# Four graph stages on one core: ScalarE takes the last stage's group ahead of the attention's closing normalisation, and GpSimd multiplies the softmax one slot earlier

## The chip, the cores and the metric

The kernel runs on one core of one Trainium2 chip. The time is the time on the device in microseconds (us), from launch to end. The core has five engines with a queue each, which work in order: TensorE (PE, matmuls; PEld is its weight load), VectorE (DVE), ScalarE (ACT), GpSimd (POOL) and SyncE (SP, which here only starts the DMAs). An engine waits at a semaphore until another one has counted it up.

## The reference

The input `x` holds 64 batches of 128 nodes by 128 features. Four graph layers follow one another, each with a residual and a layer norm:

```python
x = _layernorm(x + _L0_gnn_ref(x, adj, ...))         # two graph convolutions, then LSTMs of 1 to 4 steps
x = _layernorm(x + _L1_gnn_ref(x, adj, ...))         # convolution, two linear layers with batch norm
x = _layernorm(x + _L2_gnn_ref(x, W_lin, W_val, a, W_out, adj, src, dst))
x = _layernorm(x + _L3_gnn_ref(x, adj, adj, W1, W2, W3))
```

The two that matter here:

```python
def _L2_gnn_ref(H, W_lin, W_val, a, W_out, A0, src, dst):      # attention over 256 edges, 4 heads
    e = einsum(leaky_relu(Xq[:, src] + Xq[:, dst], 0.2), a) + log(A0[src, dst] + 1e-8)
    ex = exp(e - segment_max(e, src)[src])
    attn = ex / segment_sum(ex, src)[src]
    return segment_sum(attn * Xv[:, dst], src) @ W_out.T

def _L3_gnn_ref(x, adj, S, W1, W2, W3):                        # three convolutions with adj * S
    h = relu(adj2 @ (x @ W1)); h = relu(adj2 @ (h @ W2)); return adj2 @ (h @ W3)
```

## The kernel before

The 64 batches stay in SBUF as the tile `X`, in 16 groups of 4 batches (512 columns). The function `l2_l3` computes layers L2 and L3 in one loop of 56 slots. The order of work on an engine is the order in which its part of the function is written: in each slot every engine issues its pieces for several groups, each piece some slots behind the one before it. Slots 0 to 21 hold the attention's first half (projections, edge scores); with `j = i - 19`, slots 19 to 37 hold its second half, and from slot 37 on (`i >= L3`) each slot also holds one slot of L3. The slots 37 and 38 thus have both.

**The second half of the attention, for group g.** PE takes the edges' values (L1134, L1135), DVE multiplies them by the attention weights (L1262, tile `e_av`, semaphore `weighed`), PE sums them onto the nodes (L1158, semaphore `spread`), ACT copies that from PSUM to `e_y` (L1212), PE multiplies by W_out (L118 on `e_y`, semaphore `out`). DVE adds the result to `X` (L1306, semaphore `added2`) and takes the statistics (L1270, L980); POOL makes 1/root of the variance in two small instructions (`root_rows`, L988 and L990); DVE makes the bias `e_below` (L1319); ACT at last normalises the four batches in place (L1217, four instructions), one slot after DVE's L1319. That is the closing normalisation, and PE's first product of L3 for group g waits for its semaphore `m.normed`.

**The softmax** is done once for each half k of the groups, with its steps spread over slots from SOFT[k], which is 14 and 22. In slot SOFT[k]+3 DVE runs a scan (L1246) and the reciprocal of the sums (L1249, tile `s_top`), ahead of the statistics of that slot. POOL multiplies `se` by `s_top` (L1075), and PE transposes the product in slot SOFT[k]+4 (L1166), at the end of its slot. In slot SOFT[k]+5 DVE copies the weights to `attn` (L1252).

**L3** has five products per group: (0) adj2 on `X` (L118 on `adj,X`), (1) by W1 in two parts (`f_ax` as weights), (2) adj2 again in two parts (L1392), (3) by W2 in four parts (`f_a1`, 512 columns) and (4) by W3 (L1402), then the last adj2 product. Products (3) and (4) run one slot behind, the last one two. Each result leaves PSUM either by ACT alone (relu, L1439, tiles `f_h`) or as a high part by ACT (L124) and a low part by DVE (L131), which waits for the high part. So the first thing in L3 is a chain: PE product (0), ACT `f_ax`, DVE `f_ax`, PE product (1). The tables that set this order:

```python
BEHIND = (0, 0, 0, 1, 1)
ORDER = [(0, 0), (3, 0), LAST, (3, 1), (1, 0), (1, 1), (3, 2), (3, 3), (2, 0), (2, 1), NEXT, (4, 0)]
```

In the first L3 slot only (0, 0), (1, 0), (1, 1), (2, 0) and (2, 1) exist. DVE works an L3 slot at the start of its slot, PE at the end, and ACT does so after the closing normalisation.

Of the kernel before, what the change touches and what calls it, by code (L numbers as in the profile page):

```python
# [91 lines left out]
def live(i, behind):  # L92

    return 0 <= i - behind < NG


def wait(eng, sem, value):

    if value > 0:
        eng.wait_ge(sem, value)  # L100


def group4(ap):

    return [ap[:, b * 128:(b + 1) * 128] for b in range(GB)]
# [16 lines left out]
def take_hi(nc, out, psum, func=ACT.Copy):  # L122

    return nc.scalar.activation(out, psum, func)  # L124
# [859 lines left out]
def root_rows(nc, pool, mv, power, g, gathered, guarded, ready):  # L984

    pool.wait_ge(gathered, g + 1)
    var = mv[:, g * GB:(g + 1) * GB, 1]
    nc.gpsimd.tensor_scalar(var, var, EPS_NORM, None, ALU.add).then_inc(guarded, 1)  # L988
    pool.wait_ge(guarded, g + 1)
    nc.gpsimd.tensor_tensor(var, var, power[:, :], ALU.pow).then_inc(ready, 1)  # L990


def l2_l3(nc, m, out):


    with ExitStack() as ctx:
# [41 lines left out]
        SOFT = (NG // 2 + 6, NG + 6)  # L1038

        l3_tensor, l3_scalar, l3_vector, l3_gpsimd, l3_sync, L3_DEPTH = l3(nc, m, ctx, out, added2)  # L1040
        L3 = FIRST + NG + 2
# [3 lines left out]
        with nc.Block() as block:  # L1045
            @block.sync
            def _(sp):
                l3_sync(sp)

            @block.gpsimd  # L1050
            def _(pool):
                def normalise(g):
                    x2 = X[:, g, :].rearrange("p (b d) -> p b d", b=GB)
                    mean, rstd = [mv[:, g * GB:(g + 1) * GB, k].unsqueeze(2).broadcast_to([128, GB, D]) for k in range(2)]
                    root_rows(nc, pool, mv, power, g, gathered, guarded, ready)
                    if g in ON_ACT:
                        return
                    nc.gpsimd.tensor_tensor(x2, x2, mean, ALU.subtract).then_inc(centred, 1)
                    pool.wait_ge(centred, g + 1 - len([n for n in ON_ACT if n < g]))
                    pool.wait_ge(ready, g + 1)  # L1060
                    nc.gpsimd.tensor_tensor(x2, x2, rstd, ALU.mult).then_inc(normed, 1)

                nc.gpsimd.memset(power[:, :], -0.5).then_inc(made, 1)
                pool.wait_ge(made, 1)
                for i in range(SLOTS):
                    j = i - FIRST
                    for k in range(2):
                        if i == SOFT[k] + 1:

                            pool.wait_ge(soft, 5 * k + 3)  # L1070
                            nc.gpsimd.tensor_tensor(se[:, k, :], se[:, k, :], top[:, :], ALU.subtract).then_inc(lowered, 1)
                        if i == SOFT[k] + 4:

                            pool.wait_ge(shared, 3 * k + 2)
                            nc.gpsimd.tensor_tensor(se[:, k, :], se[:, k, :], top[:, :], ALU.mult).then_inc(shared, 1)  # L1075
                    if live(i, 1):
                        normalise(i - 1)
                    if live(j, 2):
                        root_rows(nc, pool, m.mv, power, j - 2, gathered2, guarded2, ready2)
                    if i >= L3:  # L1080
                        l3_gpsimd(pool, i - L3)
# [92 lines left out]
            @block.scalar  # L1174
            def _(act):
                def slot(i, parity):
                    u = (parity + 1) % 2
                    j = i - FIRST
                    if live(i, 0):

                        wait(act, back, i - 1)
                        nc.scalar.activation(z[:, parity, :], pre2[:, i, :], ACT.Identity, bias=m.bn2[:, 1:2],
                                             scale=m.bn2[:, 0:1]).then_inc(scaled, 1)
                    if i - 2 in ON_ACT:
                        g = i - 2
                        act.wait_ge(lowered_a, ON_ACT.index(g) + 1)
                        for b, x in enumerate(group4(X[:, g, :])):
                            n = g * GB + b
                            last = nc.scalar.activation(x, x, ACT.Identity, bias=below[:, n:n + 1], scale=mv[:, n, 1:2])
                        last.then_inc(normed_a, 1)  # L1190
                    if live(i, 6):
                        act.wait_ge(summed, i - 5)

                        wait(act, scored, i - 7)
                        nc.scalar.activation(lz[:, parity, :, :], sums, ACT.Prelu, alpha=SLOPE).then_inc(leaked, 1)
                    if live(i, 3):
                        act.wait_ge(turned, i - 2)
                        take_hi(nc, xt[:, u, HI, :], ps[:, 0, :]).then_inc(thi, 1)
                    if live(i, 4):
                        act.wait_ge(qv, i - 3)  # L1200
                        take_hi(nc, V[:, HI, i - 4, :, :], qvp[:, :, V_, :]).then_inc(qvhi, 1)

                        take_hi(nc, q[:, parity, HI, :, :], qvp[:, :, Q_, :]).then_inc(qvhi, 1)
                    for k in range(2):
                        if i == SOFT[k] + 2:
                            act.wait_ge(lowered, k + 1)
                            nc.scalar.activation(se[:, k, :], se[:, k, :], ACT.Exp).then_inc(raised, 1)
                    if live(j, 1):

                        act.wait_ge(spread, j)  # L1210
                        wait(act, out_, j - 1)
                        nc.scalar.activation(y[:, :], ps[:, SUM_BANK, :], ACT.Copy).then_inc(copied, 1)  # L1212
                    if live(j, 4):
                        g = j - 4
                        act.wait_ge(shifted, g + 1)
                        for b, x in enumerate(group4(X[:, g, :])):
                            last = nc.scalar.activation(x, x, ACT.Identity, bias=below[:, g * GB + b:g * GB + b + 1],  # L1217
                                                        scale=m.mv[:, g * GB + b, 1:2])
                        last.then_inc(m.normed, 1)
                    if i >= L3:  # L1220
                        l3_scalar(act, i - L3)
                for i in range(SLOTS):
                    slot(i, i % 2)

# [296 lines left out]
```

## Time and profile before

| what | value |
|---|---|
| median of 3 runs | 858.91 us (858.69 to 859.82) |
| the profiled execution | 859.65 us, of which the span is 857.9 us |
| mean granted TensorE clock | 0.955 |
| busy: PE, DVE, ACT, POOL | 765.2, 545.6, 451.6, 210.4 us |
| second half of the attention, about | 557 to 616 us of the span |
| L3 | 615 to the end |

The span is the time between the first and the last instruction; 1.75 us of the execution lie around it. The profiled execution was 0.74 us over the median of the others. The granted clock is TensorE's, as a share of 2.4 GHz: 1.00 is 2.4 and 0.50 is 1.2 GHz. In rows of the timeline the first number is the start in us, the second the time that the instruction (or a group of them) took, and a bracket tells how long the engine had been idle before it and what released it.

### The profile page before, as it was taken

How to read it: one execution, taken by the hardware profiler on the slowest of the kernel's cores; microseconds unless marked ns; L12 is line 12 of the kernel's file. 1: busy time of each engine (PE TensorE's matmuls, PEld its weight loads, DVE VectorE, ACT ScalarE, POOL GpSimd, SP SyncE). 2: the span in 40 equal slices, each digit the busy share in tenths (PEclk: the TensorE clock that was granted, in tenths of full speed). 3: DMA queues.
4: the chain of work that ended last, by engine and by line, in shares of the span. 5: the costliest groups of instructions: out<-in, count | busy, mean ns of one | idle time of the engine just before them, and what ended most of it. 6: DMA issues, size and time to landing. Idle time of an engine off the chain costs nothing. (4 is left out here: it accounts for less than half of the span.)

```text
span 857.9 us, 12485 instructions
## 1 busy us (share of the span) xinstructions
PE 765.2 (89%) x4589; PEld 644.0 (75%) x4589; DVE 545.6 (64%) x1371; ACT 451.6 (53%) x796; POOL 210.4 (25%) x341
## 2 busy tenths in 40 slices
PE   2999988999999999488596799899799999999995
PEld 1899766889998888355332677688688999999994
DVE  4466698777777676699676678598613434343433
ACT  1233786676777556255575576545544444434441
POOL 1033353221110010766101477233301010101011
PEclk9799999999999999699997899999989999999998
DMA  4321700000000000000000000000000000000001
GB/s 154 93 76 42 219 6 1 1 0 1 2 1 1 0 1 1 0 1 0 1 0 0 1 2 1 1 2 2 1 1 1 26 13 26 13 25 13 25 13 50
DMA packets 14909, 17.54 MB, mean 20 GB/s; under 512 B 1408, under 2 KB 10368, under 8 KB 14720
## 3 DMA queue, kind: packets, MB, share of 16 engines
q1 hardware_dynamic: 14848, 16.74, 6.5%
q8 instruction: 37, 0.61, 0.3%
q14 instruction: 24, 0.20, 0.1%
HBM read 12.54 MB, written 4.19 MB: 20 GB/s over the span
## 5 line engine op out<-in xcount | busy, mean ns | idle before, releaser
L686 ACT ACTIVATE gates<-ps,lbias 128x512 f32<-128x512 f32 (+1 forms) x252 | 145.9, 637 | 19.5 <-PE ps L112 13.7
L628 POOL TENSOR_TENSOR H<-hf,H 128x512 fp32r<-128x512 f32 (+1 forms) x36 | 55.3, 1535 | 205.3 <-DVE H L706 205.3
L110 PE MATMUL ps<-H,lstm 128*128 128x512 f32 (+1 forms) x252 | 94.9, 377 | 7.5 <-ACT gates L686 5.4
L112 PE MATMUL ps<-H,lstm 128*128 128x512 f32 (+1 forms) x252 | 93.9, 373 | 0.0
L111 PE MATMUL ps<-H,lstm 128*128 128x512 f32 (+1 forms) x252 | 93.5, 371 | 0.0
L1439 ACT ACTIVATE f_h<-ps 128x512 f32<-128x512 f32 x96 | 57.3, 597 | 67.6 <-PE ps L112 64.3
L699 DVE TENSOR_TENSOR hf<-gates,tanc 128x512 f32<-128x512 f32 (+1 forms) x72 | 59.9, 833 | 38.8 <-ACT tanc L675 31.1
L131 DVE TENSOR_TENSOR f_a<-ps,f_a 128x512 fp32r<-128x512 f32 x32 | 22.1, 692 | 88.3 <-ACT f_a L124 88.3
L675 ACT ACTIVATE tanc<-cell 128x512 f32<-128x512 f32 (+1 forms) x72 | 42.1, 585 | 59.1 <-DVE cell L732 55.8
L110 PEld LDWEIGHTS ps<-H,lstm 128*128 128x128 f32 x252 | 48.1, 191 | 19.3 <-ACT gates L686 7.0
L1402 PE MATMUL ps<-whole,f_h 128*128 128x128 f32 x512 | 59.9, 275 | 0.7 <-ACT f_h L1439 0.7
L1402 PEld LDWEIGHTS ps<-whole,f_h 128*128 128x128 f32 x512 | 58.5, 192 | 1.1 <-ACT f_h L1439 1.1
L988 POOL TENSOR_SCALAR f_mv<-f_mv 128x4 f32<-128x4 f32 x16 | 3.6, 227 | 214.1 <-DVE f_mv L980 214.1
L110 PE MATMUL ps<-hs,lstm 128*128 128x512 f32 (+1 forms) x144 | 52.1, 362 | 2.1 <-DVE hs L709 2.1
L112 PEld LDWEIGHTS ps<-H,lstm 128*128 128x128 f32 x252 | 48.0, 191 | 7.7
L111 PEld LDWEIGHTS ps<-H,lstm 128*128 128x128 f32 x252 | 48.3, 192 | 7.1
L110 PE MATMUL ps<-f_a,late 128*128 128x512 f32 x128 | 52.7, 411 | 0.0
L112 PE MATMUL ps<-hs,lstm 128*128 128x512 f32 (+1 forms) x144 | 51.6, 358 | 0.0
L111 PE MATMUL ps<-hs,lstm 128*128 128x512 f32 (+1 forms) x144 | 51.5, 357 | 0.0
L112 PE MATMUL ps<-f_a,late 128*128 128x512 f32 x128 | 50.3, 393 | 0.0
L111 PE MATMUL ps<-f_a,late 128*128 128x512 f32 x128 | 50.3, 393 | 0.0
L970 PE MATMUL ps<-c_hid,whole 128*128 128x512 f32 x64 | 31.0, 641 | 7.2 <-ACT c_hid L940 7.2
(224 smaller groups left out, 1848.3 us busy)
## 6 DMA issues: line engine op xcount, KB each, us to landing
xt<-in_xt SPq DMA_DIRECT2D x16, 256.0 KB, 2.7
out<-f_res SPq DMA_DIRECT2D x32, 128.0 KB, 1.9
lraw<-in_lstm_w SPq DMA_DIRECT2D x1, 2048.0 KB, 9.3
late_raw<-in_late_w SPq DMA_DIRECT2D x1, 768.0 KB, 4.2
whole<-in_whole_w SPq DMA_DIRECT2D x1, 576.0 KB, 4.1
gnn<-in_gnn_w SPq DMA_DIRECT2D x1, 192.0 KB, 2.3
row_i<-in_src SPq DMA_DIRECT2D x1, 128.0 KB, 4.1
row_i<-in_dst SPq DMA_DIRECT2D x1, 128.0 KB, 3.9
```

The lines of the kernel that those rows point to most:

```text
L110: nc.tensor.matmul(out, wh, xh, start=start, stop=False)
L111: nc.tensor.matmul(out, wh, xl, start=False, stop=False)
L112: return nc.tensor.matmul(out, wl, xh, start=False, stop=stop)
L131: return nc.vector.tensor_tensor(out, psum, f32(hi), ALU.subtract)
L628: nc.gpsimd.tensor_tensor(lo_, cols(c, hf[:, c.q, 0:c.n]), f32(hi_), ALU.subtract).then_inc(H_done, 1)
L675: nc.scalar.activation(tanc[:, c.q, 0:c.n], cell[:, c.q, 0:c.n], ACT.Tanh).then_inc(tanh_done, 1)
L686: nc.scalar.activation(gates[:, c.q, g, 0:c.n], ps[:, 4 * c.q + g, 0:c.n], ACT.Tanh if g == 2 else ACT.Sigmoid, bias=m.lbias[:, col:col + ...
L699: nc.vector.tensor_tensor(hf[:, q, 0:c.n], gates[:, q, 3, 0:c.n], tanc[:, q, 0:c.n], ALU.mult).then_inc(h_raw, 1)
L970: last = nc.tensor.matmul(ps[:, q, :], whole(m, "L1W2", t), hid[:, q, t, :], start=t == 0, stop=t == 1)
L988: nc.gpsimd.tensor_scalar(var, var, EPS_NORM, None, ALU.add).then_inc(guarded, 1)
L1402: last = nc.tensor.matmul(ob, h2[:, t, c], whole(m, "L3W3", t), start=t == 0, stop=t == 3)
L1439: nc.scalar.activation(BUF[s][:, k, :], ps[:, BANK[s][k], :], ACT.Relu).then_inc(hi[s], 1)
```

## The change

Two edits in `l2_l3`, no other. On ACT, `l3_scalar`, which is all of L3's work for the slot, stands ahead of the closing normalisation (L1217 before, L1219 now) in place of behind it. On POOL, the softmax's multiplication stands in slot SOFT[k]+3 in place of SOFT[k]+4. Both instructions keep their waits.

```diff
@@ -1069,7 +1069,7 @@
 
                             pool.wait_ge(soft, 5 * k + 3)
                             nc.gpsimd.tensor_tensor(se[:, k, :], se[:, k, :], top[:, :], ALU.subtract).then_inc(lowered, 1)
-                        if i == SOFT[k] + 4:
+                        if i == SOFT[k] + 3:
 
                             pool.wait_ge(shared, 3 * k + 2)
                             nc.gpsimd.tensor_tensor(se[:, k, :], se[:, k, :], top[:, :], ALU.mult).then_inc(shared, 1)
@@ -1210,6 +1210,8 @@
                         act.wait_ge(spread, j)
                         wait(act, out_, j - 1)
                         nc.scalar.activation(y[:, :], ps[:, SUM_BANK, :], ACT.Copy).then_inc(copied, 1)
+                    if i >= L3:
+                        l3_scalar(act, i - L3)
                     if live(j, 4):
                         g = j - 4
                         act.wait_ge(shifted, g + 1)
@@ -1217,8 +1219,6 @@
                             last = nc.scalar.activation(x, x, ACT.Identity, bias=below[:, g * GB + b:g * GB + b + 1],
                                                         scale=m.mv[:, g * GB + b, 1:2])
                         last.then_inc(m.normed, 1)
-                    if i >= L3:
-                        l3_scalar(act, i - L3)
                 for i in range(SLOTS):
                     slot(i, i % 2)
```

**ACT around slot 37**, before. The x12 are the closing normalisations of the groups 12, 13 and 14 (four instructions each), the x4 further down is that of group 15:

```order
L1217 ACTIVATE X<-X,e_below,mv 128x128 x4
L1212 ACTIVATE e_y<-ps 128x512
L1217 ACTIVATE X<-X,e_below,mv 128x128 x12
L124 ACTIVATE f_ax_5226<-ps 128x512
L1439 ACTIVATE f_h1_5227<-ps 128x512 x2
L124 ACTIVATE f_a1_5228<-ps 128x512 x2
L1217 ACTIVATE X<-X,e_below,mv 128x128 x4
L124 ACTIVATE f_ax_5226<-ps 128x512
```

The same place now, with the start of the second and the third L3 slot:

```order
L1219 ACTIVATE X<-X,e_below,mv 128x128 x8
L124 ACTIVATE f_ax_5226<-ps 128x512
L1439 ACTIVATE f_h1_5227<-ps 128x512 x2
L124 ACTIVATE f_a1_5228<-ps 128x512 x2
L1219 ACTIVATE X<-X,e_below,mv 128x128 x4
L124 ACTIVATE f_ax_5226<-ps 128x512
L1439 ACTIVATE f_h2_5229<-ps 128x512 x2
L1439 ACTIVATE f_h1_5227<-ps 128x512 x2
L1439 ACTIVATE f_h2_5229<-ps 128x512 x2
L124 ACTIVATE f_a1_5228<-ps 128x512 x2
L124 ACTIVATE f_s3_5230<-ps 128x512
L1219 ACTIVATE X<-X,e_below,mv 128x128 x4
```

Group 14's normalisation went from ahead of L3's first slot to behind it, and group 15's from ahead of the second slot to behind it.

**POOL around slots 25 and 26**, as a piece of the difference; the pair L988, L990 is `root_rows` of one group of the attention:

```order
 L988 TENSOR_SCALAR mv<-mv 128x4
 L990 TENSOR_TENSOR mv<-mv,d_power 128x4
-L988 TENSOR_SCALAR mv<-mv 128x4
-L990 TENSOR_TENSOR mv<-mv,d_power 128x4
 L1075 TENSOR_TENSOR se<-se,s_top 128x256
 L988 TENSOR_SCALAR mv<-mv 128x4
```

The pair of group 4 stood ahead of the multiplication (L1075) of the second softmax and now stands behind it. At the first softmax (slots 17 and 18) POOL has no other instruction in between, and its order there is the same as before; so it is on PE, DVE and SP everywhere.

## Rows read from the trace of the kernel before

**Rows 1.** The page: busy time by engine, and the granted clock in 40 slices.

```profile
PE 765.2 (89%) x4589; PEld 644.0 (75%) x4589; DVE 545.6 (64%) x1371; ACT 451.6 (53%) x796; POOL 210.4 (25%) x341
...
PEclk9799999999999999699997899999989999999998
```

**Rows 2.** Timeline at the end of the second softmax, slots 25 and 26.

```profile
576.13 1.75 DVE L1249 RECIPROCAL s_top<-s_top 128x256 f32<-128x256 f32 x1
...
578.04 0.13 DVE L1319 SCALAR_TENSOR_TENSOR e_below<-mv 128x4 f32<-128x4 f32 x1
...
578.21 0.23 POOL L988 TENSOR_SCALAR mv<-mv 128x4 f32<-128x4 f32 x1 [3.97 <-DVE mv L980]
...
578.52 1.04 POOL L990 TENSOR_TENSOR mv<-mv,d_power 128x4 f32<-128x4 f32 x1
578.69 0.68 DVE L1306 TENSOR_TENSOR X<-ps,X 128x512 f32<-128x512 f32 x1
...
579.53 0.73 POOL L1075 TENSOR_TENSOR se<-se,s_top 128x256 f32<-128x256 f32 x1
...
580.32 0.44 PE L1166 MATMUL ps<-ident,se 128*128 128x128 f32 x2 [2.08 <-POOL se L1075]
...
581.52 1.05 PE L118 MATMUL ps<-whole,e_y 128*128 128x128 f32 x8
```

**Rows 3.** Timeline in slot 23, where POOL subtracts beside DVE.

```profile
568.64 0.72 POOL L1071 TENSOR_TENSOR se<-se,s_top 128x256 f32<-128x256 f32 x1 [1.87 <-DVE s_top L1238]
568.75 0.63 DVE L1319 SCALAR_TENSOR_TENSOR e_below<-mv 128x4 f32<-128x4 f32 x1
```

**Rows 4.** Timeline in a steady slot after the softmax.

```profile
589.88 0.69 DVE L1306 TENSOR_TENSOR X<-ps,X 128x512 f32<-128x512 f32 x1 [0.51 <-PE ps L118]
```

**Rows 5.** Timeline from the attention into L3, slots 35 to 38.

```profile
613.96 3.17 ACT L1217 ACTIVATE X<-X,e_below,mv 128x128 f32<-128x128 f32 x8
...
615.11 1.06 PE L118 MATMUL ps<-adj,X 128*128 128x128 f32 x8
...
617.40 1.65 ACT L1217 ACTIVATE X<-X,e_below,mv 128x128 f32<-128x128 f32 x4 [0.28 <-DVE e_below L1319]
...
618.96 0.57 ACT L124 ACTIVATE f_ax<-ps 128x512 fp32r<-128x512 f32 x1
...
620.31 0.58 PE L110 MATMUL ps<-late,f_ax 128*128 128x256 f32 x1 [4.14 <-DVE f_ax L131]
...
623.28 0.60 ACT L1439 ACTIVATE f_h<-ps 128x512 f32<-128x512 f32 x1 [0.68 <-PE ps L112]
...
623.93 3.78 PE L1392 MATMUL ps<-adj,f_h 128*128 128x128 f32 x16 [0.69 <-ACT f_h L1439]
...
629.12 0.74 PE L110 MATMUL ps<-f_a,late 128*128 128x512 f32 x1
```

**Rows 6.** Timeline of the same work in the second and third L3 slot.

```profile
636.50 1.95 PE L1392 MATMUL ps<-adj,f_h 128*128 128x128 f32 x16
...
643.58 0.69 DVE L131 TENSOR_TENSOR f_ax<-ps,f_ax 128x512 fp32r<-128x512 f32 x1 [0.20 <-ACT f_ax L124]
...
646.25 0.28 PE L110 MATMUL ps<-late,f_ax 128*128 128x256 f32 x1
...
647.66 0.40 PE L110 MATMUL ps<-f_a,late 128*128 128x512 f32 x1
```

**Rows 7.** Windows round idle times of PE and after: stretch, length, busy by engine, PEclk.

```profile
87.00:89.00 2.00, 0.00 (x0) 0.00 (x0) 1.14 (x3) 0.60 (x1) 1.45 (x3) 1.00 0.00 0
89.00:91.00 2.00, 1.95 (x7) 1.64 (x8) 0.00 (x0) 1.98 (x3) 0.00 (x0) 0.84 0.43 111
...
580.30:584.00 3.70, 3.68 (x29) 3.52 (x30) 3.29 (x13) 0.10 (x1) 1.27 (x2) 1.00 0.00 0
616.20:620.30 4.10, 0.00 (x0) 0.00 (x0) 1.82 (x10) 3.05 (x8) 1.32 (x3) 0.89 0.00 0
...
629.00:630.00 1.00, 1.00 (x5) 0.87 (x5) 0.13 (x2) 0.83 (x3) 0.00 (x0) 0.67 0.00 0
```

## The prediction

> **What bounds the kernel now.** I read the page first, then the timeline at the two places that the diff touches, then windows for the clock. PE is busy for 89% of the span and the next engine, DVE, for 64% [rows 1], so the end is set by PE's work and by the few waits in which PE stands still. The reader should look in the timeline for the brackets behind PE rows. At the first place, the end of the second softmax, PE stands still for 2.08 us until POOL's product of `se` is there [rows 2]. At the second, the entry into L3, it stands still for 4.14 us until DVE's `f_ax` is there [rows 5]. Between the two the attention's slots are bound by PE: DVE waits for PE's W_out product, 0.51 us in the slot shown [rows 4]. After the entry, L3 has PE at work all the time. So what PE gains at either place should reach the end unless a later wait takes it back.
>
> The second idle time has a consequence. The row of windows from 616.20 to 620.30 has a mean clock of 0.89 while PE did nothing [rows 7]: the clock was full at first and 0.50 at the end. 0.11 times 4.10 us over the missing half gives 0.9 us of low clock, so it fell at about 619.4, 3.2 us after PE's last work. What follows shows half speed: the 16 matmuls of L1392 take 3.78 us, against 1.95 us in the next slot [rows 5, 6].
>
> **The softmax on POOL.** The reciprocal ends at 576.13 + 1.75 = 577.88. POOL then does `root_rows` of group 4, whose long part ends at 579.56, and only then the multiplication, 579.53 to 580.26; PE starts 0.06 later [rows 2]. Now the multiplication waits for the reciprocal alone. With less than 0.1 us from the semaphore to its start (PE needed 0.06), it runs from 577.96 to 578.69 and PE starts at 578.75 in place of 580.32. Gain on PE: 1.57 us, and 0.5 us of idle time are left.
>
> What is late next? The moved wait has `root_rows` of group 4 queued behind it on POOL: 0.73 us of multiplication, then 1.35 us from the start of L988 to the end of L990, so it ends at about 580.1. DVE's L1319, which wants it, comes at 581.08 at the end of slot 26, and ACT's normalisation after that. Cover 1.0 us, cost nothing. DVE is the other one. It has work without a gap here, and PE's next W_out product has to wait for DVE's add L1306, which ends at 578.69 + 0.68 = 579.37 [rows 2]. PE would come to it at 579.95 (581.52 less 1.57). That cover of 0.58 us is nearly used up by a contention: in slot 23 POOL's subtraction ran 568.64 to 569.36, and DVE's small L1319, started at 568.75, took 0.63 us in place of 0.13, which pushes what follows on DVE by 0.5 us [rows 3, 2]. The moved multiplication now meets the L1319 at 578.04 in just that way; before, it met only DVE work that reads PSUM. So the add ends at about 579.9 and the two are even. In the following slots DVE makes up 0.5 us on PE per slot, the time that it waited there [rows 4], so PE's cover grows again. I take 1.5 us of the 1.57 and keep 1.0 to 1.6 as bounds, the lower one for a DVE whose whole 0.5 us lands on the path.
>
> The Trainium skill states this contention as a rule (SBUF — State Buffer, section "SBUF: two separate sides"): DVE and GpSimd share a pair of ports under an exclusive lock, and a DVE instruction with two SBUF inputs waits until a GpSimd instruction that reads SBUF is over. The trace agrees: L1319 ended at 569.38, with POOL's end at 569.36 [rows 3]. By the rule DVE's cost is what the sum above already bounds.
>
> The first softmax (k = 0) brings nothing: POOL's order is the same there.
>
> **The entry into L3 on ACT.** PE ends product (0) of group 0 at 615.11 + 1.06 = 616.17. ACT ends the normalisations of the groups 12 and 13 at 617.13, waits for DVE's `e_below` of group 14, and normalises it from 617.40 on, and starts `f_ax` at 618.96. PE starts 1.35 us after ACT's `f_ax`, at 620.31 [rows 5]. Now `f_ax` follows group 13 directly. ACT's starts overlap the former end by 0.09 us (618.96 against 619.05), so it starts at 617.04, 1.92 us earlier. DVE is through with its slot by 617.40, as ACT's release there shows, and takes the low part at 617.64 without delay. PE starts at 618.39. Gain: 1.9 us, idle time left 2.2 us. Bounds 1.6 (the normalisation alone, if ACT's wait for `e_below` ahead of it were replaced by another) to 1.95.
>
> Where do the normalisations go? Four instructions take about 1.57 us net. Group 14's now stands after the high parts of product (2), at about 4.9 us after PE's restart; what queues behind it is `f_ax` of group 1, which PE wants only after the parts (3, 0) and (3, 1). These are 12 matmuls at some 0.235 us, 2.8 us; ACT and DVE need 0.6 + 0.7 us after the normalisation, so about 0.7 us of cover is left. Group 15's stands after ACT's part of (4, 0). In the third L3 slot DVE's `f_ax` ended at 643.58 + 0.69 = 644.27 and PE wanted it at 646.25 [rows 6]: 2.0 us of cover against at most 1.6. Nobody wants groups 14 and 15 for another 13 L3 slots. Cost nothing; were both covers gone it would be 1.6 twice, 3.2 us.
>
> **The clock.** This is the largest unknown. PE stood still for 4.14 us and the clock fell; now it stands still for 2.2 us. The nearest rows disagree. After the idle time of 2.08 us that ends at 580.32 the clock stayed at 1.00 [rows 7, 2]. After the 2 us ahead of 89 it fell: 0.84 in the next 2 us, though PE was at work [rows 7]. So both outcomes have their price worked out.
> - Falls: if it comes 3.2 us after PE's last work again, PE has then worked for 1.0 us at full clock. 12 matmuls on `f_ax` take 1.41 us at full (646.25 to 647.66) and 2.97 us at low clock (620.31 to 623.28) [rows 5, 6], so those eight are done 1.0 us earlier than at low clock. The window from 629 to 630 has 0.67, so the low stretch ended at 629.66, 5.7 us after PE's last wait had ended at 623.93; with the same distance it would end about as (3, 0) starts, whose first matmul then takes 0.40 in place of 0.74 us [rows 5 to 7]; of that I count 0.1. Gain 1.1 us beside the 1.9.
> - Stays: from PE's restart to (3, 0) it took 629.12 - 620.31 = 8.8 us. At full clock it is 1.6 for the `f_ax` matmuls, 0.7 for ACT's copy, 1.95 for L1392 and 1.4 for the copy of its second part by ACT and DVE, 5.6 us. That gives 3.2, and 0.3 for (3, 0)'s first matmuls: 3.5 us.
>
> The Trainium skill's rule (TensorE: Matmul & The Clock Gate, section "Why this matters for your kernels") is to keep PE's idle gaps between bursts short, since a long one brings the half clock back. By the rule the shorter gap would keep the clock, and the time would be the second rival's below. The trace goes against it at 89 us and with it at 580 us [rows 7].
>
> **The sum**, against the profiled execution's own 859.65 us: 859.65 - 1.5 - 1.9 - 1.1 = 855.15. That execution was 0.74 us above the median of the runs, so the median should be near 854.5.
>
> **The rivals.**
> 1. *The clock stays high* at the entry. 859.65 - 1.5 - 1.9 - 3.5 = 852.75, and 852.0 against the median. For: half the idle time, and 580 us. Against: 89 us. If executions differ in this, single times fall into two groups 2.4 us apart.
> 2. *The softmax's gain is lost*, since DVE, which has no slack in slot 26 and is pushed by the port contention, holds PE's W_out product. 859.65 - 3.0 = 856.65, or 856.0 for the median.
> 3. *ACT's order brings nothing*: something else is late next at the entry, for example `f_ax` of group 1 behind the normalisation, at both slots. Only the 1.5 us are left: 858.1, or 857.4.
> 4. *The text of the change does less than it says.* At the first softmax it is so already. If POOL's multiplication also waited for another thing at the second and the entry's gain were taken back at (1, 0), the time would be 858.9.
> 5. *Slower*: the clock falls later, after PE has restarted, and stays low in the dense part of L3. The page has one slice of 21.4 us at 0.6 [rows 1], that is a low stretch of 13 to 17 us, at another place where PE waits again and again between pieces. The entry has three such waits on ACT and DVE. Its price is half its length where PE has no other slack, 8.5 us, less the gain of 6.9: 859.65 - 6.9 + 8.5 = 861.2. It decides from 14 us of low clock on; against it, from (3, 0) on PE has nothing to wait for, and the low stretch of 10.2 us ended right there.
>
> **Chances.** Forecast 0.47, rival 1 0.31, rival 2 0.08, rival 3 0.07, rival 4 0.04, rival 5 0.03. About 0.2% (1.7 us) is what a measurement of this kernel can tell from no change. Rival 3 lies at that edge and I split it: faster 0.90, same 0.07, slower 0.03. The range takes in the forecast and the rivals 1 and 2 with the bounds of the unknown costs: 851.5 to 857.0.
>
> **What the new profile would show.** POOL's L1075 starting 0.1 us after the reciprocal and PE idle for 0.5 us ahead of L1166; DVE's L1319 there at some 0.6 us; PE's W_out product of the next slot without a wait for DVE. At the entry, ACT's `f_ax` right after eight, not twelve, instructions of L1219, and PE idle 2.2 us. The clock in the windows after that tells the forecast from rival 1. PE's rows for (1, 0) in the second and third L3 slots must have no bracket. I am wrong if PE's idle time is shorter at both places and reappears as a wait further on, or if low clock lasts into the third L3 slot.

## The result and the profile after

| | before | changed |
|---|---|---|
| median of 6 runs | 858.92 us (857.20 to 859.82) | 853.36 us (851.27 to 854.43) |
| ratio, 95% interval | 1 | 0.9932 (0.9916 to 0.9949) |
| profiled execution, its span | 859.65, 857.9 us | 852.99, 851.2 us |
| mean granted clock | 0.955 | 0.960 |

The kernel is faster by 5.6 us (4.4 to 7.2 by the interval). The forecast was 854.5 in a range of 851.5 to 857.0, so the median lies 1.1 us below the forecast and 1.4 us above the first rival's 852.0. The two profiled executions differ by 6.66 us, and their traces show where those come from. Two executions of the experiments below, 1538 us in act_only and 4225 us in after_again, took far longer than all others, and no time or ratio counts them. The page of the changed kernel, busy time and clock, answers to [rows 1]: PE's busy time fell by 3.1 us, since more of its matmuls run at full clock now.

```profile
PE 762.1 (90%) x4589; PEld 640.5 (75%) x4589; DVE 545.4 (64%) x1371; ACT 451.2 (53%) x796; POOL 210.4 (25%) x341
...
PEclk9799999999999999699988799999999999999998
```

**The softmax.** Timeline of the changed kernel, slots 25 and 26, against [rows 2]:

```profile
576.02 1.75 DVE L1249 RECIPROCAL s_top<-s_top 128x256 f32<-128x256 f32 x1
...
577.86 0.72 POOL L1075 TENSOR_TENSOR se<-se,s_top 128x256 f32<-128x256 f32 x1 [3.73 <-DVE s_top L1249]
577.93 0.67 DVE L1319 SCALAR_TENSOR_TENSOR e_below<-mv 128x4 f32<-128x4 f32 x1
...
578.63 0.44 PE L1166 MATMUL ps<-ident,se 128*128 128x128 f32 x2 [0.50 <-POOL se L1075]
...
579.12 0.68 DVE L1306 TENSOR_TENSOR X<-ps,X 128x512 f32<-128x512 f32 x1
...
579.91 0.97 PEld L118 LDWEIGHTS ps<-whole,e_y 128*128 128x128 f32 x8 [0.35 <-issue]
```

POOL multiplies 0.09 us after the reciprocal has ended, and PE's idle time is 0.50 in place of 2.08 us. DVE's small L1319 meets the multiplication and takes 0.67 us. DVE's add then ends at 579.80, and PE's weight load for the W_out product, which waits for that, starts at 579.91 after 0.35 us of idle time that the row puts down to "issue": the waiting is on a semaphore whose releaser this view does not name; that it is DVE's add is tested by after_early below.

**The entry into L3.** Timeline of the changed kernel, against [rows 5]:

```profile
612.45 3.17 ACT L1219 ACTIVATE X<-X,e_below,mv 128x128 f32<-128x128 f32 x8
...
613.61 1.06 PE L118 MATMUL ps<-adj,X 128*128 128x128 f32 x8
...
615.53 0.58 ACT L124 ACTIVATE f_ax<-ps 128x512 fp32r<-128x512 f32 x1
...
616.88 0.38 PE L110 MATMUL ps<-late,f_ax 128*128 128x256 f32 x1 [2.22 <-DVE f_ax L131]
...
619.26 2.05 PE L1392 MATMUL ps<-adj,f_h 128*128 128x128 f32 x16 [0.69 <-ACT f_h L1439]
...
621.84 1.64 ACT L1219 ACTIVATE X<-X,e_below,mv 128x128 f32<-128x128 f32 x4
...
622.73 0.50 PE L110 MATMUL ps<-f_a,late 128*128 128x512 f32 x1 [0.52 <-DVE f_a L131]
...
635.20 1.06 PE L118 MATMUL ps<-adj,X 128*128 128x128 f32 x8
```

`f_ax` follows eight, not twelve, instructions of the normalisation, PE idles 2.22 in place of 4.14 us, and L1392's 16 matmuls take 2.05 in place of 3.78 us: in this execution the clock did not fall. Windows of the changed kernel round the idle time (columns as in rows 7) say so directly:

```profile
614.70:616.80 2.10, 0.00 (x0) 0.00 (x0) 1.79 (x10) 1.41 (x4) 0.81 (x2) 1.00 0.00 0
616.90:622.70 5.80, 4.62 (x36) 4.22 (x36) 1.41 (x3) 3.15 (x7) 0.39 (x2) 1.00 0.00 0
```

The 6.66 us between the two traces, added up along PE (in us):

| stretch on PE | before | changed | gain |
|---|---|---|---|
| up to the reciprocal | 576.13 | 576.02 | 0.11 |
| reciprocal to L1166 | 4.19 | 2.61 | 1.58 |
| L1166 to the end of product (0) of group 0 | 35.85 | 36.04 | -0.19 |
| idle time at the entry (to 620.31, to 616.88) | 4.14 | 2.21 | 1.93 |
| (1, 0) to (3, 0) | 8.81 | 5.85 | 2.96 |
| (3, 0) to product (0) in the third L3 slot (641.86, 635.20) | 12.74 | 12.47 | 0.27 |

The first row is as small as this because the two traces have low clock in the same places up to the softmax. That is not so of every pair, as the next section shows.

### The profile page after: what moved, and what is told of

It reads as the page before. It is cut to its first block and busy times, and to the rows that moved or that the text cites. A ratio compares the mean times of both kernels' runs of the same rounds, so it can differ in the third digit from the quotient of the medians.

```text
span 851.2 us, 12485 instructions
## 1 busy us (share of the span) xinstructions
PE 762.1 (90%) x4589; PEld 640.5 (75%) x4589; DVE 545.4 (64%) x1371; ACT 451.2 (53%) x796; POOL 210.4 (25%) x341
## 3 DMA queue, kind: packets, MB, share of 16 engines
HBM read 12.54 MB, written 4.19 MB: 20 GB/s over the span
## 5 line engine op out<-in xcount | busy, mean ns | idle before, releaser
L988 POOL TENSOR_SCALAR f_mv<-f_mv 128x4 f32<-128x4 f32 x16 | 3.6, 227 | 209.0 <-DVE f_mv L980 209.0
```

## The experiments

In the timed comparisons each ratio is against runs of the kernel before on the same chip, whose medians were 859.72, 859.86 and 859.75 us in the three batches, some 0.9 us above the first ones. Times are therefore compared by ratio, and 0.001 of ratio is 0.86 us.

Executions of the same code also differ ahead of everything that was changed. Eleven of the thirteen usable traces (all but the two of the early L1319) have the same instructions up to the second softmax's reciprocal, and it starts anywhere from 574.28 to 578.08 us. The earliest, that of before and the latest, from after_half, before and before_fill16:

```profile
574.28 1.75 DVE L1251 RECIPROCAL s_top<-s_top 128x256 f32<-128x256 f32 x1
...
576.13 1.75 DVE L1249 RECIPROCAL s_top<-s_top 128x256 f32<-128x256 f32 x1
...
578.08 1.75 DVE L1249 RECIPROCAL s_top<-s_top 128x256 f32<-128x256 f32 x1
```

The traces differ in where they have low clock. In ten of them there is some between 18 and 33 us, in act_again, after_half and after_fill8_early there is none. Windows of the changed kernel and of after_fill8_early:

```profile
18.00:33.00 15.00, 10.31 (x49) 9.64 (x48) 6.68 (x26) 1.09 (x3) 0.00 (x0) 0.54 0.29 88
18.00:33.00 15.00, 11.16 (x55) 10.31 (x54) 6.81 (x27) 1.25 (x3) 0.00 (x0) 1.00 0.26 87
```

The mean granted clock of a whole execution goes with it: 0.955 to 0.962 in the ten, 0.966 to 0.968 in the three. It is on record for the executions without a trace too. The changed kernel's two lowest times, 851.27 and 851.39 us, have 0.970 and 0.972, its four others 0.960. So a median of a few executions also depends on how many of them are of the one kind or the other. Where that matters below, executions of like mean clock are compared. The grouping was made after the results were known, and for executions without a trace it is an inference.

**pool_only**: the POOL edit alone.

```diff
-                        if i == SOFT[k] + 4:
+                        if i == SOFT[k] + 3:
```

> The kernel before with POOL's multiplication moved to slot SOFT[k]+3 and nothing else. Theory (two gains that add up, the ACT part much the larger): PE idles 0.5 us in place of 2.08 ahead of L1166, about 0.3 us of the gain is lost to DVE's add that waits on the held L1319, and about 1.3 us reach the end: 857.6 us against 858.92. PE still idles 4.1 us at the entry into L3 and the clock falls there. Rival (the softmax's gain is lost on the way): 858.9, no change.

Measured: 856.84 us, ratio 0.9956 (0.9940 to 0.9973), a gain of 3.8 us (2.3 to 5.2). That is more than the 1.3 us of the theory, whose value lies outside the interval. Among executions of like mean clock it is about 3.0 us (857.54 against a mean of 860.5 for 0.955 to 0.958, a mean of 856.7 against 859.6 for 0.964 and 0.965; two of before's, at 0.960, belong to neither). The trace has the idle time of 0.51 us ahead of L1166 and of 4.14 us at the entry, as expected, and low clock behind it (0.50 from 620 to 622), but a shorter low stretch: (1, 0) to product (0) of the third L3 slot takes 19.74 us, against 21.55 before. Timeline of pool_only:

```profile
620.01 0.58 PE L110 MATMUL ps<-late,f_ax 128*128 128x256 f32 x1 [4.14 <-DVE f_ax L131]
...
623.63 2.05 PE L1392 MATMUL ps<-adj,f_h 128*128 128x128 f32 x16 [0.69 <-ACT f_h L1439]
...
639.75 1.06 PE L118 MATMUL ps<-adj,X 128*128 128x128 f32 x8
```

So the theory's gain at the softmax is real, and something is missing from its account of the POOL edit.

**act_only** and **act_again**: the ACT edit alone, twice, since the only trace of act_only is that of its 1538 us execution. The diff is against the kernel before.

```diff
+                    if i >= L3:
+                        l3_scalar(act, i - L3)
                     if live(j, 4):
...
-                    if i >= L3:
-                        l3_scalar(act, i - L3)
```

> The kernel before with L3's work ahead of the closing normalisation on ACT and nothing else. Theory: PE idles 2.2 us at the entry in place of 4.14, worth 1.9 us. Where the clock stays at 1.00 another 3.2 us come: about 853.8; where it falls after all, 1.1 us: about 855.9. Rival (the shift by the softmax part is what saved the clock): the clock falls in this trace, and the time is 855.9.

> The same kernel as act_only, whose profiled execution was useless (the whole of it at 1.8 times the usual duration). Theory: PE idle 2.2 us at the entry and 2.1 us at the softmax; 0.9943 of before where the clock stays at the entry (4.9 us less), 0.9965 where it falls (3.0 us less). Rival: nothing gained beyond 1.9 us, 0.9978.

Measured: 0.9951 (0.9934 to 0.9969) and 0.9955 (0.9940 to 0.9970), a gain of 3.9 us (2.6 to 5.2) by the second. Both of act_again's theory values, 0.9943 with the clock kept and 0.9965 with it lost, lie inside its interval; the rival's 0.9978 does not. At the entry its trace is that of the changed kernel, idle 2.22 us and full clock after it, so the clock can stay there without the POOL edit. The two edits' gains add up to 7.7 us, where the changed kernel has 5.8 by its ratio and 6.4 in after_again; the intervals overlap, so this is no sign that one edit takes from the other. The missing piece of pool_only stands in the same trace, at the softmax, where POOL's old order leaves PE 2.07 us idle. Timeline of act_again:

```profile
579.43 0.44 PE L1166 MATMUL ps<-ident,se 128*128 128x128 f32 x2 [2.07 <-POOL se L1075]
...
580.64 1.75 PE L118 MATMUL ps<-whole,e_y 128*128 128x128 f32 x8
582.18 2.93 PE L1158 MATMUL ps<-srce,e_av 128*128 128x128 f32 x16
...
615.85 1.06 PE L118 MATMUL ps<-adj,X 128*128 128x128 f32 x8
```

and windows of act_again after it:

```profile
579.50:580.80 1.30, 1.30 (x8) 1.13 (x9) 1.17 (x9) 0.02 (x1) 0.35 (x2) 1.00 0.00 0
581.00:584.00 3.00, 3.00 (x16) 3.00 (x16) 2.02 (x5) 0.00 (x0) 0.72 (x1) 0.50 0.01 3
584.30:586.00 1.70, 1.70 (x13) 1.42 (x12) 1.01 (x7) 0.86 (x2) 0.93 (x2) 1.00 0.00 0
```

The clock fell 1.4 us after PE was back at work. From L1166 to the start of product (0) it is 36.42 us here (579.43 to 615.85), against 34.79 in the trace of before (580.32 to 615.11): the fall costs 1.6 us. The same idle time, 2.07 to 2.09 us, is in four traces: in that of before it kept the clock [rows 7], in this one and in the two of before_fill and before_fill16 it lost it, and there the same stretch takes 36.40 and 36.39 us. The POOL edit shortens the idle time to 0.50 to 0.58 us, and in none of the nine traces with that does the clock fall there. The shorter wait, less what DVE's late add takes back (1.4 us together), and this fall (1.6 us) add up to the 3.0 us of pool_only. That most executions of before fall there is argued from these four traces; for the others no trace shows it.

**slot37_only**: in slot 38 the normalisation of group 15 stands ahead of L3 again.

```diff
-                    if i >= L3:
+                    if i == L3:
                         l3_scalar(act, i - L3)
...
+                    if i > L3:
+                        l3_scalar(act, i - L3)
```

> The changed kernel, but only in slot 37 does L3 stand ahead of the normalisation; in slot 38 the normalisation of group 15 stands first again, as before. Theory (group 14's move is the whole gain, group 15's is free either way): as the changed kernel, 853.4 us, and PE's (1, 0) of the second and third L3 slot without a wait. Rival (group 15's move carries part of the gain): 0.8 to 1.6 us slower, 854.2 to 855.0, with a wait of PE for f_ax in the second L3 slot.

Measured: 0.9928 (0.9913 to 0.9943), which the timing cannot tell from the changed kernel's 0.9932. The trace can. Timeline of slot37_only in the second L3 slot:

```profile
621.73 3.18 ACT L1219 ACTIVATE X<-X,e_below,mv 128x128 f32<-128x128 f32 x8
...
624.81 0.58 ACT L124 ACTIVATE f_ax<-ps 128x512 fp32r<-128x512 f32 x1
...
625.42 0.69 DVE L131 TENSOR_TENSOR f_ax<-ps,f_ax 128x512 fp32r<-128x512 f32 x1 [2.80 <-ACT f_ax L124]
...
626.17 0.39 PE L110 MATMUL ps<-late,f_ax 128*128 128x256 f32 x1 [0.48 <-DVE f_ax L131]
```

Eight normalisations in a row hold up `f_ax` and then PE. From (1, 0) of the first slot to product (0) of the third it takes 19.07 us (616.78 to 635.85), against 18.32 in the changed kernel: beside group 14's move, group 15's carries 0.75 us, with the wait that the rival named and just under its 0.8. In the kernel before, group 15's old place had next to no price, since only its own four instructions stood ahead of `f_ax` there and not eight. before_fill16 (below), with that order and full clock at the entry, needs 12.62 us from (3, 0) to product (0) of the third slot, against 12.47.

**before_fill** and **before_fill16**: the clock's price by itself. Extra matmuls keep PE at work in the kernel before's idle time; the diff is that of the second.

```diff
             product(s, k, g).then_inc(prod[s], 1)
+            if (s, k, i) == (0, 0, 0):
+                for _ in range(16):
+                    nc.tensor.matmul(ps[:, 7, 0:128], m.ident[:, :], m.ident[:, :], start=True, stop=True)
```

> The kernel before with 32 extra matmuls of the identity by itself (128 columns, into PSUM bank 7, which nobody reads) on PE between product (0) of group 0 and (1, 0). They take about 3.6 us at full clock and fit in PE's idle time of 4.14 us, so PE's next matmul starts no later. Theory (the low clock behind the idle time costs 3.2 us by itself): the clock stays at 1.00, (3, 0) starts about 5.9 us after (1, 0) in place of 8.8, and the time is 858.9 - 3.2 = 855.7. Rival (the copies of ACT and DVE set the pace there, and the clock costs little): 858.9 to 858.0.

Measured: 1.0004 (0.9992 to 1.0017), no change. But the experiment was mis-sized. Each call with f32 operands is two instructions in the trace, so the filling took twice as long as meant. Timeline of before_fill:

```profile
617.67 1.06 PE L118 MATMUL ps<-adj,X 128*128 128x128 f32 x8
...
618.56 7.31 PE L1433 MATMUL ps<-ident 128*128 128x128 f32 x64
...
622.12 0.69 DVE L131 TENSOR_TENSOR f_ax<-ps,f_ax 128x512 fp32r<-128x512 f32 x1 [2.19 <-ACT f_ax L124]
625.63 0.37 PE L110 MATMUL ps<-late,f_ax 128*128 128x256 f32 x1
...
631.45 0.50 PE L110 MATMUL ps<-f_a,late 128*128 128x512 f32 x1 [0.52 <-DVE f_a L131]
```

PE was 2.8 us late (DVE's part was there at 622.8), and then needed 5.82 us in place of 8.81 to (3, 0). Loss and gain cancel.

> The kernel before with 16 such calls (32 instructions, 3.65 us) in its idle time of 4.14 us. Run before_fill had twice as many as meant and put PE back by 2.8 us; this is the size that fits. Theory (the clock alone is worth about 3 us): PE starts (1, 0) at its usual time, (3, 0) 5.85 us later in place of 8.8, time 0.9965 of before, some 3.0 us less. Rival (clock worth little): within 0.5 us of before.

Measured: 0.9973 (0.9961 to 0.9985), 2.3 us faster (1.3 to 3.4). The idle time of the kernel before, filled and nothing else changed, brings this. In its trace the filling takes 3.74 us, PE then waits 0.57 us for `f_ax`, and (3, 0) comes 5.84 us after (1, 0). Timeline of before_fill16:

```profile
619.56 3.74 PE L1433 MATMUL ps<-ident 128*128 128x128 f32 x32
623.87 0.38 PE L110 MATMUL ps<-late,f_ax 128*128 128x256 f32 x1 [0.57 <-DVE f_ax L131]
...
629.71 0.50 PE L110 MATMUL ps<-f_a,late 128*128 128x512 f32 x1 [0.52 <-DVE f_a L131]
...
642.33 1.06 PE L118 MATMUL ps<-adj,X 128*128 128x128 f32 x8
```

The gain is nearer 2 than the forecast 3.0 us, which its interval still holds. pool_only's trace shows why it may be lower: not every low stretch is as long as the one in [rows 5].

**after_again** and **after_fill8**: does the changed kernel lose the clock at the entry in executions that were not profiled?

```diff
             product(s, k, g).then_inc(prod[s], 1)
+            if (s, k, i) == (0, 0, 0):
+                for _ in range(8):
+                    nc.tensor.matmul(ps[:, 7, 0:128], m.ident[:, :], m.ident[:, :], start=True, stop=True)
```

> The changed kernel once more, beside the next ones on the same chip. Theory (its idle time of 2.2 us loses the clock in some executions and not in others): times spread over some 3 us, about 0.993 of before; a trace with a low stretch of 3 to 7 us behind the entry into L3 would show the other outcome. Rival (2.2 us never loses it): no low stretch there in any trace, and the spread has another place.

> The changed kernel with 8 extra matmul calls of the identity by itself on PE in the idle time at the entry into L3 (16 instructions, as each call of two f32 operands is two, at 0.114 us: 1.8 us of the 2.2). PE's (1, 0) starts no later. Theory (executions that lose the clock there pull the median up): no low stretch at the entry in any execution, times 0.5 to 1 us below the changed kernel's. Rival (it never loses it there): the same as the changed kernel within 0.2 us.

Measured: 0.9926 (0.9913 to 0.9940) and 0.9920 (0.9906 to 0.9934). The difference is not resolved. Neither trace has low clock at the entry; in after_fill8 the filling takes 1.95 us and leaves 0.44 us of idle time. The times are thus inconclusive, but the traces side with after_again's rival, that the spread has another place: the spans of after and after_again differ by 1.3 us (851.2 and 852.5), and so do the starts of their reciprocals (576.02 and 577.32).

**after_shift**: the same idle time, moved in time by work ahead of it.

```diff
+                    if j == 15:
+                        for _ in range(8):
+                            nc.tensor.matmul(ps[:, 7, 0:128], m.ident[:, :], m.ident[:, :], start=True, stop=True)
                     if live(j, 2):
```

> The changed kernel with 8 extra matmul calls in the attention's slot 34, where PE is the bound: all that follows comes 1.8 us later, the idle time of 2.2 us at the entry with it, and its length is the same. Theory A (whether such an idle time loses the clock depends on when it falls, as for the 2.08 us at the softmax): in some executions a low stretch of 3 us or more at the entry, times up to 3 us above the rest. Theory B (2.2 us there never loses it): the changed kernel plus 1.8 us, 0.9947 of before, with no low stretch at the entry in the trace.

Measured: 0.9964 (0.9951 to 0.9978), 3.3 us above after_again's ratio where 1.8 us of work were added. Timeline of after_shift:

```profile
616.80 1.06 PE L118 MATMUL ps<-adj,X 128*128 128x128 f32 x8
...
620.08 0.58 PE L110 MATMUL ps<-late,f_ax 128*128 128x256 f32 x1 [2.23 <-DVE f_ax L131]
...
627.16 0.50 PE L110 MATMUL ps<-f_a,late 128*128 128x512 f32 x1 [0.52 <-DVE f_a L131]
```

and its windows:

```profile
620.00:621.00 1.00, 0.92 (x4) 0.92 (x5) 0.03 (x1) 0.00 (x0) 0.49 (x2) 0.50 0.00 0
...
623.00:624.00 1.00, 0.31 (x3) 0.31 (x3) 0.00 (x0) 0.60 (x1) 0.00 (x0) 0.83 0.00 0
624.00:625.00 1.00, 1.00 (x11) 1.00 (x10) 0.00 (x0) 0.11 (x1) 0.00 (x0) 1.00 0.00 0
```

2.23 us of idle time, as long as in the changed kernel, and the clock is at 0.50 when PE comes back. (3, 0) follows after 7.08 us, not 5.85. So the forecast's case exists. It costs 1.2 us in this trace, since the clock was back after some 3 us. The time is theory A's: theory B's 0.9947 lies just outside the interval.

**after_half**: an idle time between the two.

```diff
                         for b, x in enumerate(group4(X[:, g, :])):
+                            if i == L3 and b == 2:
+                                l3_scalar(act, 0)
```

(with `if i > L3:` ahead of `l3_scalar(act, i - L3)` where it stands now)

> The changed kernel, but two of group 14's four normalisations stand ahead of L3's first slot on ACT and two in its midst, after the first product's high part is due. PE's idle time at the entry is then 2.2 + 0.36 + 0.78 = 3.4 us, between the two kernels' 2.2 and 4.1. Theory (the longer the idle time, the surer the fall): a low stretch at the entry in the trace; cost 1.1 us of idle time and 1.3 to 3 us of clock, 0.9954 to 0.9975 of before. Rival (only idle times near 4 us lose it there): no low stretch, 0.9939.

Measured: 0.9959 (0.9947 to 0.9971), within the theory's range. PE idles 3.37 us, from 612.93 to 616.30, the clock falls 1.0 us after its return and stays low for over 6 us. Windows of after_half:

```profile
616.30:617.30 1.00, 1.00 (x8) 1.00 (x9) 0.00 (x0) 0.00 (x0) 0.00 (x0) 0.98 0.00 0
617.40:624.00 6.60, 5.91 (x28) 5.62 (x28) 1.10 (x2) 2.74 (x6) 0.00 (x0) 0.50 0.00 0
```

From (1, 0) to the third slot's product (0) it is 20.50 us (616.30 to 636.80) against 18.32: 2.2 us.

**after_early** and **after_fill8_early**: the contention of POOL and DVE.

```diff
+                    if live(j, 3) and i == SOFT[1] + 3:
+                        v.wait_ge(ready2, j - 2)
+                        c = slice((j - 3) * GB, (j - 2) * GB)
+                        nc.vector.scalar_tensor_tensor(out=below[:, c], in0=m.mv[:, c, 0], scalar=-1.0, in1=m.mv[:, c, 1],
+                                                       op0=ALU.mult, op1=ALU.mult).then_inc(shifted, 1)
                     for k in range(2):
                         if 0 <= i - SOFT[k] < 4:
                             softmax(k, i - SOFT[k])
...
-                    if live(j, 3):
+                    if live(j, 3) and i != SOFT[1] + 3:
```

> The changed kernel with DVE's L1319 of slot 25 ahead of that slot's scan and reciprocal, so that it doesn't meet POOL's multiplication. Theory (the lock on the two engines' SBUF access costs 0.2 to 0.3 us on the path): that L1319 takes 0.13 us in place of 0.67, PE's W_out product after L1166 starts without its 0.35 us of waiting, and the stretch from L1166 to the end of product (0) is 35.85 us, as in the kernel before, in place of 36.04. The time can't show 0.2 us. Rival (another thing makes DVE late there): L1319 still 0.6 us, or the stretch stays at 36.04.

> Both helps together: the 8 extra matmul calls at the entry into L3 and the earlier L1319. Theory: 0.2 us below after_fill8, so 853.2 us or 0.9918 of before, the best of all if the clock is safe at the entry. Rival: no different from the changed kernel, 0.9926.

Measured: after_early 0.9935 (0.9917 to 0.9953), which cannot show 0.2 us. The trace can: with L1319 out of the way, DVE's add ends at 579.10 + 0.68 = 579.78 and no longer holds PE. Timeline of after_early:

```profile
579.10 0.68 DVE L1306 TENSOR_TENSOR X<-ps,X 128x512 f32<-128x512 f32 x1
...
579.23 0.44 PE L1166 MATMUL ps<-ident,se 128*128 128x128 f32 x2 [0.58 <-POOL se L1075]
...
580.44 1.05 PE L118 MATMUL ps<-whole,e_y 128*128 128x128 f32 x8
```

From L1166 to the end of product (0) it takes 35.85 us (579.23 to 615.08), exactly as in the kernel before, and 0.19 less than in the changed kernel. PE pays 0.08 us of it back as idle time ahead of L1166, since the reciprocal now has L1319 ahead of it. Both helps together gave 852.12 us (851.56 to 852.53), ratio 0.9906 (0.9891 to 0.9922), the lowest of all; 852.12 is 7.6 us below its own batch's 859.75. Its interval overlaps the changed kernel's 0.9926 (0.9913 to 0.9940). Its four times lie within 1.0 us, while the changed kernel's first six cover 3.2, but the entry's clock need not be the reason: all four have a mean clock of 0.968 to 0.970, which in the traces goes with no low clock between 18 and 33 us. At 0.970 after_again has one execution, of 852.44 us, and after_fill8 one, of 852.23. So most of its lead can be the mix of executions, and what the two helps are worth together is not resolved.

## Why the prediction was right, and where not

- **What bounds the kernel** held: each idle time of PE that went reached the end. The spans differ by 6.7 us and the table's stretches add up to 6.66.
- **The softmax's idle time**: forecast 1.57 us gained and 0.5 left, measured 1.58 and 0.50. DVE's L1319 took 0.67 us, as forecast from [rows 3], but the add and PE's product were not even: PE's product, which the forecast had without a wait, waited 0.35 us as PE's row has it, and 0.19 us of that were left on the way to L3. The estimate of 1.5 us for the whole compares with 1.39 in the traces. One reading was loose: the old multiplication (579.53 to 580.26) met not only DVE work that reads PSUM but also L1270 (`e_stats<-X`, from 579.88), which reads SBUF alone, by one input.
- **The step that failed here** is the sentence that made 1.5 us the whole value of the POOL edit. It read from one trace that the clock stays at 1.00 after 2.08 us [rows 7]. In three of four traces it fell, at 1.6 us each. pool_only alone gained 3.8 us (2.3 to 5.2), or about 3.0 among executions of like mean clock.
- **The entry's idle time**: forecast 1.9 gained and 2.2 left; measured 1.93 and 2.22.
- **The clock at the entry**: the forecast had it fall, 3.2 us after PE's last work. In the profiled execution it stayed, and so in slot37_only, act_again, after_again and after_early, the other traces with the unchanged idle time at its usual place; with the idle time moved, in after_shift, it fell. So this step failed too: the forecast chose the wrong one of its two cases for every trace of the changed order at its usual place. Rival 1 gave 852.75 for the profiled execution, against 852.99 measured. Its 3.5 us for the clock were 2.96 + 0.27: (3, 0) came 5.85 us after (1, 0) and not 5.6, as the pieces ahead of it took 2.38, 2.05 and 1.42 us and not 2.3, 1.95 and 1.4.
- **The normalisations' new places**: forecast free. PE's (1, 0) had no wait in the second and third slots, as said. But the forecast saw only what the move could cost, and not that group 15, left in its old place behind the moved group 14, would have cost 0.75 us (slot37_only).
- **The median**: the forecast took the profiled execution's 0.74 us above the median over to the new kernel. There it was 0.37 us below. The forecast's 855.15 less 0.74, given as 854.5, came within 1.1 us of the measured 853.36 with a clock term too small by 2.1 us, a gain at the softmax that was not in it, and this offset, so the nearness of the number is partly luck; the range, which held all three cases, is what stood.
- **Idle time and clock**: length alone does not decide. 2.22 us at the entry kept the clock in five traces and 2.23 us lost it in after_shift. The Trainium skill's rule (TensorE: Matmul & The Clock Gate, section "Why this matters for your kernels") is to keep PE's idle gaps between bursts short. The five traces agree with it. after_shift and the softmax's 2.07 to 2.09 us, which lost the clock in three of four traces, show that about 2 us was not short enough there.
- The rivals 2, 3 and 5 are refuted: 0.19 us were lost at the softmax, not 1.5; act_again gained 3.9 us; and no low stretch of the entry reached the third L3 slot. Rival 4 was right that POOL's order at the first softmax is unchanged, and wrong in its time.

## What to carry to other kernels

An in-order engine that starts a new stage should do the first link of that stage's chain before the last stage's closing work, if nobody waits for that work soon; look at who consumes it and how many slots later. Price an idle time of TensorE as its length plus what the clock does afterwards, and take that from several traces: one trace tells one outcome of several. Before two traces or two medians are compared, look whether their clocks agree ahead of the change. Where an idle time can't be removed, a few matmuls of no use can stand in it, but count them in instructions of the trace first, since a filling that is too long costs what it saves.

## What was not expected of the hardware

- The same idle time of TensorE kept the clock in one execution and lost it in another: 2.07 to 2.09 us at the softmax, kept once and lost three times in four traces; 2.22 to 2.23 us at the entry, kept in five traces, lost in the one where 1.8 us of work had been added ahead of it. 3.37 and 4.14 us lost it in every trace that has them (one, and two).
- The fall can come after the engine is back at work: 1.4 us after in act_again, 1.0 us after in after_half, during the idle time at the entry in [rows 7] and in after_shift. The low stretch that follows was anything from some 3 to 10 us long, which is why the same idle time of 4.14 us cost 3.2 us in the trace of before and 1.4 in that of pool_only (21.55 and 19.74 us for the stretch that takes 18.32 at full clock).
- Executions of the same code were up to 3.8 us apart before they came to anything that was changed, with low clock in different places from 18 us on.
- A DVE instruction on 4 columns took 0.67 us in place of 0.13 beside POOL's multiplication, in each of the traces with POOL's new order that have L1319 in its old place. The Trainium skill has this as a rule (SBUF — State Buffer, section "SBUF: two separate sides"): DVE and GpSimd share a pair of ports, and a GpSimd instruction that reads SBUF and a DVE instruction with two SBUF inputs shut each other out of it for their whole length. The traces agree, and after_early, which only moves that instruction, gives the 0.19 us on PE's path back.
- A matmul call with f32 operands of 128 columns is two instructions of 0.11 us each at full clock in these traces (64 for 32 calls in before_fill, 7.31 us).
